# A two-way GRU scan over an image: r from v and -u, h on GpSimd, 64x64 products

## The chip, the cores and the metric

The kernel runs on all 8 cores of one Trainium2 chip. Each core takes one image of the batch; the cores exchange nothing. The time is that of the slowest core, in microseconds of the device. The median of three runs of the kernel before is 497.82 us (497.0 to 498.63).

## The reference, cut to what matters

```python
# x: 8 images, 192 channels, 128 x 128 pixels; D = 64
y = group_norm(x)                               # 32 groups of 6 channels
def scan(seq):                                  # along the rows or the columns, forward or reverse
    xg = (seq @ Wi.T + bi) @ W_ih.T + b_ih      # gates r, z, n of the input
    for t in range(128):
        hr, hz, hn = split(h @ W_hh.T + b_hh)
        r = sigmoid(xr + hr); z = sigmoid(xz + hz)
        n = tanh(xn + r * hn)
        h = (1 - z) * n + z * h
    return h @ Wo.T + bo                        # for every step
out = x + (right(y) + down(y) + left(y) + up(y)) / 4
```

## The kernel before

**Layout.** Everything is fp32. Channels lie on partitions, pixels along the free axis. The 64 hidden channels of two opposite directions share one 128-partition buffer: c = 0 is right (partitions 0 to 63) with left (64 to 127), c = 1 is down with up. A step of one c handles 128 lines of pixels, so each instruction of the scan is 128x128. For 64 channels to stay in their half, the weights of the gates are block-diagonal 128x128 matrices. Opposite directions meet in the middle of the image, where the two halves of h of c = 1 are exchanged once (`turn_h`, step 64). The image is folded: the upper half of the pixels in partitions 0 to 63, the lower half backwards in 64 to 127.

**Stages.** (1) SyncE loads x, the channels 0 to 127 as `x_low`, the 64 upper ones as `x_high`, and VectorE takes their statistics. (2) Projection: for each of 16 pairs of 512-pixel tiles, TensorE multiplies `x_low` (L395) and `x_high` (L402) with weights that hold the norm and Wi; ScalarE writes `seq`, the projected image (L305), VectorE `xn`, the input part of the n gate (L600). (3) The scan: 128 steps. (4) The output: TensorE multiplies the sum of the four directions' h (`hsum`) with Wo (L511), VectorE adds to x (L658), SyncE and ScalarE issue the stores. `x_low` and `x_high` are kept on the core from stage 1 for that sum.

**One step t of one c in the scan.** TensorE adds up in PSUM: the bias of n (L450, one bf16 product), the input's product for r on top of a bias row that ScalarE has written to PSUM (`br`, L299), the input's product for z, and the products of the old h for r, n and z (L464, in that order). ScalarE takes r = sigmoid (L316), z (L320). VectorE forms t1 = r times n's h part (L607), t2 = t1 + xn (L613); ScalarE n = tanh (L324); VectorE u = (z - 1) n (L618). GpSimd forms v = z h (L264), VectorE h = v - u (L628). GpSimd adds h to `hsum` (L272) off to the side. The two c's alternate.

**What sets the order.** Each engine runs its list in the order it is written, and waits for semaphores. TensorE's list for a step is h products of c = 0, input products of c = 1 for the same step, input products of c = 0 for the next, h products of c = 1. The wait for `h_ready` stands before all three h products, the wait for the rewritten bias row before the input's r product, the wait for z's evacuation before the input's z product. ScalarE's list: r of c = 0, n of c = 1 of the step before, the bias row of c = 0, z and n of c = 0, r, bias row, z of c = 1. VectorE and GpSimd alternate in the same manner. `keep_busy` (L373) issues products with no use ahead of stages.

## Time and profile before

| what | value |
|---|---|
| median of three runs | 497.82 us |
| the profiled execution | 495.9 us |
| its span on core 1, the slowest | 494.1 us |
| TensorE products busy, weight loads busy | 87%, 79% |
| VectorE, ScalarE, GpSimd busy | 72%, 55%, 49% |
| first product of the scan, first product of the output, at | 118.4 and 450.4 us |
| sigmoid of r, z; tanh; bias row (L316, L320, L324, L299) | 273, 356, 262, 279 ns |
| t1, t2, u, h on VectorE (L607, L613, L618, L628) | 300, 293, 292, 285 ns |
| v and the sum on GpSimd (L264, L272) | 457, 462 ns |
| bytes moved, read from and written to memory | 13.73 and 12.58 MB |

Busy shares are the part of the span in which an engine had at least one instruction running; instructions of one engine overlap in the records, so mean times count can exceed the busy time. A product in fp32 shows as two passes, each with its own weight load. The chain that ended last is followed back from the last instruction, each step to what released it.

### The profile page before, as it was taken

To read this page: it belongs to the slowest core of one execution; us is meant where nothing else is said; L and a number is where in the kernel's file an instruction comes from. 1 tells how busy PE (TensorE), PEld (TensorE's weight loads), DVE (VectorE), ACT (ScalarE), POOL (GpSimd) and SP (SyncE) were. 2 spreads that over 40 slices of the span, in tenths; PEclk is the share of its full clock that TensorE was granted. 3 is DMA by queue.
4 is the path that set the end of the run, shared out by engine and by line. 5 is a ranking of instruction groups with operands and counts; after the bars stand their busy time and mean duration, and the time that the engine had idled before them with its cause. 6 is when DMAs were issued, how large, how long until landed. Compare 5 with 4: busy or idle time off the path is not lost.

```text
span 494.1 us, 10526 instructions; the slowest of 8 cores (486.7 to 494.1 us)
## 1 busy us (share of the span) xinstructions
PE 428.9 (87%) x3426; PEld 389.9 (79%) x3426; DVE 357.3 (72%) x1180; ACT 272.5 (55%) x1060; POOL 240.0 (49%) x527
## 2 busy tenths in 40 slices
PE   0000699998999999999999999999999999998993
PEld 0000676667999999999999999999999999995551
DVE  0646844445888888888888878878888887885993
ACT  1000014445777777777777777777777777771000
POOL 0100032001677777667677766766777676762000
PEclk9999989999999999999999999999999999998998
DMA  7999300000000000000000000000000000002998
GB/s 205 231 251 281 143 1 0 1 0 2 1 3 0 3 1 3 2 2 0 3 2 1 3 1 1 1 3 1 3 1 2 1 2 3 1 1 80 328 332 284
DMA packets 9735, 26.99 MB, mean 55 GB/s; under 512 B 1360, under 2 KB 1360, under 8 KB 8400
## 3 DMA queue, kind: packets, MB, share of 16 engines
q1 hardware_dynamic: 5808, 18.88, 13.5%
q10 hardware_dynamic: 3872, 7.45, 4.8%
q8 instruction: 27, 0.44, 0.4%
q14 instruction: 28, 0.23, 0.2%
HBM read 13.73 MB, written 12.58 MB: 53 GB/s over the span
## 4 chain that ended last, share of the span: by engine, by line
PE 84%; DMA 7%; DVE 4%; SPq 2%; ACT 1%; issue 0%; DVEq 0%
PE bank L464 36%; PE bank L454 14%; PE bank L460 12%; DMA x_high<-x 7%; PE bank L511 7%; PE bank L395 6%; PE bank L402 4%; PE bank L450 3%; DVE hsum L547 2%; PE bank L373 1%; SPq L221 1%; SPq L217 1%; DVE x_low L658 0%; ACT seq L305 0%; ACT r L316 0%
## 5 line engine op out<-in xcount | busy, mean ns | idle before, releaser
L464 PE MATMUL bank<-h,wts 128*128 128x128 f32 x1530 | 201.9, 281 | 0.3 <-DVE h L628 0.3
L464 PEld LDWEIGHTS bank<-h,wts 128*128 128x128 f32 x1530 | 189.9, 191 | 1.5 <-DVE h L628 0.5
L264 POOL TENSOR_TENSOR v<-z,h 128x128 f32<-128x128 f32 x255 | 116.4, 457 | 120.1 <-ACT z L320 120.1
L272 POOL TENSOR_TENSOR hsum<-hsum,h 128x128 f32<-128x128 f32 x256 | 118.2, 462 | 20.9 <-DVE h L628 3.2
L454 PE MATMUL bank<-seq,wts 128*128 128x128 f32 x512 | 113.6, 302 | 0.0
L316 ACT ACTIVATE r<-bank 128x128 f32<-128x128 f32 x256 | 69.8, 273 | 63.9 <-PE bank L464 63.9
L607 DVE TENSOR_TENSOR bank<-bank,r 128x128 f32<-128x128 f32 x256 | 76.7, 300 | 37.9 <-ACT r L316 3.8
L460 PE MATMUL bank<-seq,wts 128*128 128x128 f32 x512 | 99.2, 274 | 1.5 <-ACT seq L305 1.5
L320 ACT ACTIVATE z<-bank,bz 128x128 f32<-128x128 f32 x256 | 91.0, 356 | 0.2 <-PE bank L464 0.2
L618 DVE SCALAR_TENSOR_TENSOR bank<-z,bank 128x128 f32<-128x128 f32 x256 | 74.7, 292 | 17.8 <-ACT bank L324 0.7
L454 PEld LDWEIGHTS bank<-seq,wts 128*128 128x128 f32 x512 | 77.0, 190 | 3.7
L460 PEld LDWEIGHTS bank<-seq,wts 128*128 128x128 f32 x512 | 77.0, 188 | 1.9 <-ACT seq L305 1.9
L613 DVE TENSOR_TENSOR bank<-xn,bank 128x128 f32<-128x128 f32 x256 | 75.0, 293 | 4.5
L628 DVE TENSOR_TENSOR h<-v,bank 128x128 f32<-128x128 f32 x256 | 72.8, 285 | 4.6
L324 ACT ACTIVATE bank<-bank 128x128 f32<-128x128 f32 x256 | 67.1, 262 | 12.9 <-DVE bank L613 1.2
L299 ACT ACTIVATE bank<-br 128x128 f32<-128x128 f32 x256 | 71.3, 279 | 4.0
L305 ACT ACTIVATE seq<-bank,bseq 64x512 f32<-64x512 f32 x32 | 21.8, 682 | 79.6 <-DVE bxn L594 53.8
L450 PE MATMUL bank<-bias_ones,bias_rows 128*128 128x128 bf16 x256 | 55.8, 218 | 0.1
L373 PE MATMUL bank<-wts 128*128 128x128 f32 x70 | 12.7, 358 | 39.6 <-DVE hsum L547 38.1
L373 PEld LDWEIGHTS bank<-wts 128*128 128x128 f32 x70 | 11.8, 263 | 40.0 <-DVE hsum L547 38.3
L600 DVE TENSOR_SCALAR xn<-bank,bxn 64x512 f32<-64x512 f32 x32 | 24.2, 755 | 24.0 <-PE bank L402 23.5
L511 PE MATMUL bank<-hsum,wts 64*128 64x256 f32 (+1 forms) x256 | 35.2, 409 | 0.0
(65 smaller groups left out, 225.8 us busy)
## 6 DMA issues: line engine op xcount, KB each, us to landing
x_low<-x SPq DMA_DIRECT2D x6, 1024.0 KB, 35.5
x_high<-x SPq DMA_DIRECT2D x8, 512.0 KB, 24.6
out<-x_low SPq DMA_DIRECT2D x16, 256.0 KB, 4.5
out<-x_low ACTq DMA_DIRECT2D x16, 256.0 KB, 4.2
out<-x_high SPq DMA_DIRECT2D x16, 128.0 KB, 4.3
out<-x_high ACTq DMA_DIRECT2D x16, 128.0 KB, 4.2
x_low<-x SPq DMA_DIRECT2D x3, 512.0 KB, 12.0
hsum<-prologue_weights ACTq DMA_DIRECT2D x1, 576.0 KB, 8.1
```

Source lines behind the costliest of these rows:

```text
L264: pool.tensor_tensor(v[:, c, :], z[:, c, :], h_before(t, c), ALU.mult).then_inc(v_ready[c], 1)
L272: pool.tensor_tensor(px, px, lanes_of(h[:, c, t % 2, :], c), ALU.add).then_inc(h_added[c], 1)
L299: act.activation(r_ps[c][:, 0:N], br[:, :], ACT.Identity).then_inc(br_written[c], 1)
L320: act.activation(z[:, c, :], z_ps[c][:, 0:N], ACT.Sigmoid, bias=bz[:, 0:1]).then_inc(z_ready[c], 1)
L450: pe.matmul(hn_ps[c][:, 0:N], bias_rows[:, :], bias_ones[:, :], start=True, stop=False, skip_group_check=True)
L454: pe.matmul(lanes_of(r_ps[c][:, 0:N], c), wx[:, 0, :], line_of(seq, c, t), start=False, stop=False, skip_group_check=True)
L460: pe.matmul(lanes_of(z_ps[c][:, 0:N], c), wx[:, 1, :], line_of(seq, c, t), start=True, stop=False, skip_group_check=True).then_inc(x_read[ ...
L464: pe.matmul(ps[:, 0:N], wh[:, gate, :], h_before(t, c), start=False, stop=True, skip_group_check=True).then_inc(ready, 1)
L607: dve.tensor_tensor(n_ps[c][:, 0:N], hn_ps[c][:, 0:N], r[:, c, :], ALU.mult).then_inc(t1_ready[c], 1)
L613: dve.tensor_tensor(t1, line_of(xn, c, t), t1, ALU.add).then_inc(t2_ready[c], 1)
L618: dve.scalar_tensor_tensor(out=n_ps[c][:, 2 * N:3 * N], in0=z[:, c, :], scalar=1.0, in1=n_ps[c][:, N:2 * N], op0=ALU.subtract, op1=ALU.mult)\
L628: dve.tensor_tensor(h[:, c, t % 2, :], v[:, c, :], n_ps[c][:, 2 * N:3 * N], ALU.subtract)\
```

## The change

Four things change together. **The recurrence is split:** since h = v - u, the h part of r is the product of v with the weights minus the product of u with them; `v_r` and `u_r` replace the product with h (`wr_minus` holds the negated weights). n and z still use h. **Engines swap:** GpSimd forms h, VectorE forms v, right before u. Each c's instructions stand together in the lists of ScalarE and VectorE. z goes to PSUM, u and n to SBUF. **Products become 64x64:** each gate product is two, one for each half. Those of h, u and v go from a half to the same half. The input and the bias go from one half to the other (`seq` is written with its halves exchanged), so they use the other two quarters of the array; semaphores now order products in different quarters into one bank (`r_has_x`, `n_has_bias`, `z_has_x`). The bias product is fp32 instead of bf16 and waits for nothing of its own. **The projected image is kept twice,** by rows (`seq_rows`) and by columns (`seq_cols`), so that each line is read contiguously; ScalarE turns it (`turn_seq`) in the projection. The room comes from `x_high`, which now lies in `hsum` and is read again from memory into freed parts of the two images from step 96 on. `hsum` is cleared in 16 pieces behind the projection.

```diff
+        AGAIN_STEP = 3 * T // 4
+
+        def x_high_again(pair):
+
+            if pair < PAIRS // 2:
+                return tile_of(seq_rows, PAIRS // 2 + pair)
+            return tile_of(seq_cols, pair - PAIRS // 4)
...
         r_ps, z_ps = bank[0:2], bank[2:4]
         hn_ps = bank[4:6]
-        n_ps = bank[6:8]
+        t_ps = bank[6:8]
+        z = [hn_ps[c][:, N:2 * N] for c in range(2)]
...
+            for c in range(2):
+                sp.wait_ge(r_has_x[c], 2 * AGAIN_STEP)
+                sp.wait_ge(z_has_x[c], 2 * AGAIN_STEP)
+            for pair in range(PAIRS):
+                for k in range(2):
+                    there = slice(k * HALF + pair * TILE, k * HALF + (pair + 1) * TILE)
+                    sp.dma_start(x_high_again(pair)[HALVES[k]], x_px[P:C, there]).then_inc(high_again, 16)
...
-            def make_v(t, c):
-
-                pool.wait_ge(z_ready[c], t + 1)
-                if turned(t, c):
-                    pool.wait_ge(h_was_turned, 2)
-                pool.tensor_tensor(v[:, c, :], z[:, c, :], h_before(t, c), ALU.mult).then_inc(v_ready[c], 1)
+            for k in range(PAIRS // 2, PAIRS):
+                pool.wait_ge(projected, 2 * (k + 1))
+                for tile in (k, PAIRS - 1 - k):
+                    pool.memset(tile_of(hsum, tile), 0.0).then_inc(hsum_cleared, 1)
+
+            def make_h(t, c):
+
+                pool.wait_ge(u_ready[c], t + 1)
+                pool.tensor_tensor(h[:, c, t % 2, :], v[:, c, :], u[:, c, :], ALU.subtract).then_inc(h_made_or_added, 1)
...
+                pool.wait_ge(h_made_or_added, h_added(t, c) - 2 if t < T - 1 or not c else h_added(t, c) - 1)
                 px = line_of(hsum, c, t)
-                pool.tensor_tensor(px, px, lanes_of(h[:, c, t % 2, :], c), ALU.add).then_inc(h_added[c], 1)
-
+                pool.tensor_tensor(px, px, lanes_of(h[:, c, t % 2, :], c), ALU.add).then_inc(h_made_or_added, 1)
+
+            pool.wait_ge(hsum_cleared, PAIRS)
...
-                    pool.wait_ge(hsum_cleared, 1)
+                make_h(t, 0)
                 if t > 0:
                     add_h(t - 1, 1)
+                make_h(t, 1)
                 add_h(t, 0)
-                make_v(t, 1)
             add_h(T - 1, 1)
...
+            def turn_seq(pair):
+
+                act.wait_ge(seq_by_act, 2 * (pair + 1))
+                rows = tile_of(seq_rows, pair).rearrange("p (a q) -> p q a", a=TILE_ROWS)
+                cols = seq_cols[:, :].rearrange("p (q a) -> p q a", a=D)[:, :, pair * TILE_ROWS:(pair + 1) * TILE_ROWS]
+                act.activation(cols, rows, ACT.Identity).then_inc(seq_turned, 1)
...
-                act.activation(tile_of(seq, m // 2)[HALVES[m % 2]], proj_ps[m % 4][LOW, :], ACT.Identity,
+                act.activation(tile_of(seq_rows, m // 2)[HALVES[1 - m % 2]], proj_ps[m % 4][LOW, :], ACT.Identity,
                                bias=bseq[LOW, 0:1]).then_inc(seq_by_act, 1)
+                if m % 2 and m > 1:
+                    turn_seq(m // 2 - 1)
...
+            turn_seq(PAIRS - 1)
...
             def gate_z(t, c):
-                act.wait_ge(pre_z[c], t + 1)
-                act.activation(z[:, c, :], z_ps[c][:, 0:N], ACT.Sigmoid, bias=bz[:, 0:1]).then_inc(z_ready[c], 1)
+                if t == 0:
+                    act.wait_ge(z_has_x[c], 2)
+                else:
+                    act.wait_ge(pre_z[c], t)
+                act.wait_ge(t1_ready[c], t + 1)
+                act.activation(z[c], z_ps[c][:, 0:N], ACT.Sigmoid, bias=bz[:, 0:1]).then_inc(z_ready[c], 1)
 
...
+                act.activation(n_gate[:, c, :], t_ps[c][:, 0:N], ACT.Tanh).then_inc(n_ready[c], 1)
...
             for t in range(T):
-                gate_r(t, 0)
-                if t > 0:
-                    gate_n(t - 1, 1)
-                if t + 1 < T:
-                    write_br(t + 1, 0)
-                gate_z(t, 0)
-                gate_n(t, 0)
-                gate_r(t, 1)
-                if t + 1 < T:
-                    write_br(t + 1, 1)
-                gate_z(t, 1)
-            gate_n(T - 1, 1)
+                for c in range(2):
+                    if turned(t, c):
+                        turn_h()
+                    gate_r(t, c)
+                    if t + 1 < T:
+                        write_br(t + 1, c)
+                    gate_z(t, c)
+                    gate_n(t, c)
...
+                pe.matmul(by_rows(proj_ps[m % 4]), scaled_low[:, :],
+                          natural(x_low, TILES - 1 - pair if back else pair, back), start=True, stop=False,
+                          skip_group_check=True)
...
                 pe.wait_ge(br_written[c], t + 1)
-                pe.matmul(lanes_of(r_ps[c][:, 0:N], c), wx[:, 0, :], line_of(seq, c, t), start=False, stop=False,
-                          skip_group_check=True)
+                for here, there in (HALVES, HALVES[::-1]):
+                    pe.matmul(seq_lanes(r_ps[c][:, 0:N], c)[there], wx[here, 0, here], seq_line(c, t)[here],
+                              start=False, stop=False, skip_group_check=True).then_inc(r_has_x[c], 1)
+
+            def b_n(t, c):
+                for here, there in (HALVES, HALVES[::-1]):
+                    pe.matmul(hn_ps[c][there, 0:N], bias_row[here, :], bias_ones[here, :], start=True, stop=False,
+                              skip_group_check=True).then_inc(n_has_bias[c], 1)
...
+                for k, (here, there) in enumerate((HALVES, HALVES[::-1])):
+                    if k == 1:
+
+                        pe.wait_ge(r_has_x[c], 2 * (t + 1))
+                    pe.matmul(seq_lanes(z_ps[c][:, 0:N], c)[there], wx[here, 1, here], seq_line(c, t)[here],
+                              start=True, stop=False, skip_group_check=True).then_inc(z_has_x[c], 1)
+
+            def of_h(ps, weights, what):
+                for lanes in HALVES:
+                    last = pe.matmul(ps[lanes, 0:N], weights[lanes], what[lanes], start=False, stop=True,
+                                     skip_group_check=True)
+                return last
+
+            def of_gate(ps, gate, what):
+                for lanes in HALVES:
+                    last = pe.matmul(ps[lanes, 0:N], wh[lanes, gate, lanes], what[lanes], start=False, stop=True,
+                                     skip_group_check=True)
+                return last
+
+            def v_r(t, c):
+                if not turned(t, c):
+                    pe.wait_ge(v_ready[c], t)
+                    of_gate(r_ps[c], 0, v[:, c, :])
+
+            def u_r(t, c):
+
+                pe.wait_ge(u_ready[c], t)
                 if turned(t, c):
                     pe.wait_ge(h_was_turned, 2)
-                h_part(r_ps[c], 0, t, c, pre_r[c])
-                h_part(hn_ps[c], 2, t, c, pre_n[c])
-                h_part(z_ps[c], 1, t, c, pre_z[c])
...
+                    of_gate(r_ps[c], 0, h_turned[:, :]).then_inc(pre_r[c], 1)
+                else:
+                    of_h(r_ps[c], wr_minus, u[:, c, :]).then_inc(pre_r[c], 1)
+
+            def h_n(t, c):
+
+                pe.wait_ge(h_made_or_added, h_made(t - 1, c))
+                pe.wait_ge(n_has_bias[c], 2 * (t + 1))
+                of_gate(hn_ps[c], 2, h_before(t, c)).then_inc(pre_n[c], 1)
+
+            def h_z(t, c):
+                pe.wait_ge(z_has_x[c], 2 * (t + 1))
+                of_gate(z_ps[c], 1, h_before(t, c)).then_inc(pre_z[c], 1)
...
+            for t in range(1, T):
+                for c in range(2):
+                    then, other = (t, 1) if c == 0 else (t + 1, 0)
+                    u_r(t, c)
+                    if then < T:
+                        x_r(then, other)
+                    b_n(t, c)
+                    h_n(t, c)
+                    h_z(t, c)
+                    if then < T:
+                        x_z(then, other)
+                        v_r(then, other)
...
+                for k in range(2):
+                    to = slab_of(tile_of(xn, m // 2), k)[HALVES[m % 2]].rearrange("p (b i j) -> p i b j", i=2, j=2)
+                    ps = slab_of(proj_ps[m % 4], k)[HIGH].rearrange("p (i b j) -> p i b j", i=2, j=2)
+                    dve.tensor_scalar(to, ps, bxn[HIGH, 0:1], None, ALU.add).then_inc(seq_by_dve, 1)
...
+            def make_v(t, c):
+
+                dve.wait_ge(z_ready[c], t + 1)
+                dve.tensor_tensor(v[:, c, :], z[c], h_before(t, c), ALU.mult).then_inc(v_ready[c], 1)
...
             def make_u(t, c):
 
                 dve.wait_ge(n_ready[c], t + 1)
-                dve.scalar_tensor_tensor(out=n_ps[c][:, 2 * N:3 * N], in0=z[:, c, :], scalar=1.0,
-                                         in1=n_ps[c][:, N:2 * N], op0=ALU.subtract, op1=ALU.mult)\
-                   .then_inc(u_ready[c], 1)
-
...
+                dve.scalar_tensor_tensor(out=u[:, c, :], in0=z[c], scalar=1.0, in1=n_gate[:, c, :], op0=ALU.subtract,
+                                         op1=ALU.mult).then_inc(u_ready[c], 1)
...
+                for c in range(2):
+                    make_t1(t, c)
+                    make_t2(t, c)
+                    make_v(t, c)
+                    make_u(t, c)
```

## Rows read from the trace of the kernel before

**Rows 1.** The page: its first line.

```profile
span 494.1 us, 10526 instructions; the slowest of 8 cores (486.7 to 494.1 us)
```

**Rows 2.** The page: what slices of 12.4 us moved, and the chain by engine.

```profile
GB/s 205 231 251 281 143 1 0 1 0 2 1 3 0 3 1 3 2 2 0 3 2 1 3 1 1 1 3 1 3 1 2 1 2 3 1 1 80 328 332 284
...
PE 84%; DMA 7%; DVE 4%; SPq 2%; ACT 1%; issue 0%; DVEq 0%
```

**Rows 3.** Timeline of scan steps: start us, us, engine line operation [idle before].

```profile
119.50 0.28 ACT L316 ACTIVATE r<-bank 128x128 f32<-128x128 f32 x1 [1.19 <-PE bank L464]
...
200.12 0.28 ACT L316 ACTIVATE r<-bank 128x128 f32<-128x128 f32 x1 [0.48 <-PE bank L464]
200.43 0.28 ACT L299 ACTIVATE bank<-br 128x128 f32<-128x128 f32 x1
200.43 0.30 DVE L607 TENSOR_TENSOR bank<-bank,r 128x128 f32<-128x128 f32 x1
200.65 0.35 ACT L320 ACTIVATE z<-bank,bz 128x128 f32<-128x128 f32 x1
200.77 0.29 DVE L613 TENSOR_TENSOR bank<-xn,bank 128x128 f32<-128x128 f32 x1
...
201.08 0.46 POOL L264 TENSOR_TENSOR v<-z,h 128x128 f32<-128x128 f32 x1 [0.23 <-ACT z L320]
201.09 0.26 ACT L324 ACTIVATE bank<-bank 128x128 f32<-128x128 f32 x1
...
201.27 0.28 ACT L299 ACTIVATE bank<-br 128x128 f32<-128x128 f32 x1
...
201.41 0.28 DVE L618 SCALAR_TENSOR_TENSOR bank<-z,bank 128x128 f32<-128x128 f32 x1
...
444.44 0.27 ACT L316 ACTIVATE r<-bank 128x128 f32<-128x128 f32 x1
```

**Rows 4.** Chain in order of time, one step of the scan: start, us, what.

```profile
171.86 1.42 PE bank L464 x12
173.27 0.06 PE bank L450
...
173.84 0.06 PE bank L450
```

**Rows 5.** Chain in order of time, projection and first step of the scan.

```profile
107.53 2.01 PE bank L395 x8
109.55 1.11 PE bank L402 x8
...
119.18 0.67 PE bank L464 x6
```

**Rows 6.** Timeline of the end of the scan, one direction left.

```profile
445.35 0.28 DVE L628 TENSOR_TENSOR h<-v,bank 128x128 f32<-128x128 f32 x1
...
445.68 0.74 PEld L464 LDWEIGHTS bank<-h,wts 128*128 128x128 f32 x6 [0.48 <-DVE h L628]
...
446.21 0.28 ACT L316 ACTIVATE r<-bank 128x128 f32<-128x128 f32 x1 [0.47 <-PE bank L464]
...
447.81 0.29 DVE L628 TENSOR_TENSOR h<-v,bank 128x128 f32<-128x128 f32 x1
```

**Rows 7.** Windows in the last part: PE, PEld, DVE, ACT, POOL, clock, DMA, GB/s.

```profile
450.50:451.50 1.00, 1.00 (x6) 0.81 (x8) 0.00 (x0) 0.00 (x0) 0.00 (x0) 0.50 0.00 0
452.13:453.18 1.05, 1.05 (x10) 0.47 (x8) 0.94 (x2) 0.00 (x0) 0.00 (x0) 1.00 0.00 0
```

**Rows 8.** Groups by line and form: busy us, mean ns, idle before.

```profile
L464 PEld LDWEIGHTS bank<-h,wts 128*128 128x128 f32 x1530 | 189.9, 191 | 1.5 <-DVE h L628 0.5
...
L264 POOL TENSOR_TENSOR v<-z,h 128x128 f32<-128x128 f32 x255 | 116.4, 457 | 120.1 <-ACT z L320 120.1
...
L305 ACT ACTIVATE seq<-bank,bseq 64x512 f32<-64x512 f32 x32 | 21.8, 682 | 79.6 <-DVE bxn L594 53.8 <-PE bank L402 25.4
...
L511 PEld LDWEIGHTS bank<-hsum,wts 64*64 64x64 f32 x128 | 7.5, 131 | 8.5 <-issue 5.7
```

More of the change, by code:

```diff
@@ L288, in _ @@
             act.preload_act_table(ACT.Sigmoid)
-            act.wait_ge(bias_step, 7)
-            for k in range(3):
-                row = slice(32 * k, 32 * k + 1)
-                act.activation(bias_rows[row], bias_parts[row, k, :], ACT.Identity).then_inc(bias_step, 1)
             def write_br(t, c):
```

209 lines of the change are left out of this document (92 added, 117 removed).

## The prediction, made before the changed kernel was run

> **What bounds the kernel now.** I read the spans of the cores first, then the page's slices and its chain by engine, then the chain in order of time inside the scan, and last the timeline of one step. The cores lie within 1.5% of each other; core 1 is the slowest and is the one profiled, 494.1 us of span in an execution of 495.9 us, against a median of 497.82 us over three runs [rows 1]. TensorE holds 84% of the chain that ended last, nearly all of that in the scan and the products on either side [rows 2]. The first sigmoid of r starts at 119.50 us and the one of the last step, same direction, at 444.44 us: 127 steps in 324.9 us, 2.559 us each [rows 3]. Inside a step the chain never leaves TensorE: 12 passes of h products (1.42), then for each direction a bias product (0.06) and the input's products for r and z, 0.57 from one bias product to the next: 1.42 + 2 x 0.57 = 2.56 [rows 4]. So the scan, two thirds of the time, is bound by TensorE's passes. An fp32 product is two passes of 128 columns, 0.112 us each where nothing is late (six in 0.67) [rows 5].
>
> Behind that stands a second limit, close by. When only one direction is left, at the end, nothing competes for TensorE: h starts at 445.35, the next h of that direction at 447.81, 2.46 us later [rows 6]. A step is thus 2.46 us of dependent work even with free engines, and 2.56 with TensorE full. Freeing TensorE alone would give back 0.10 x 127 = 12.7 us; the change also reroutes the dependent work, so that must be added up anew.
>
> **The new products.** For a direction and a step the old kernel has 5 fp32 products of full width and one bf16. The new one has 7 gate products (r from v, r from -u, n, z, two of the input, one bias, now fp32), each split into two 64x64 tiles: 28 short passes. Products from h, v and u use the two diagonal tiles, input and bias the two off-diagonal ones. What a short pass costs: two tiles of different row halves run side by side in this trace. Eight passes of 256 columns take 2.01 us at full width and 1.11 at 64 rows [rows 5], and eight of 64x64 in the last part fit into 1.05, the gap to the next form included (the row counts their eight loads) [rows 7]; per column pair of passes that is the slot of one full pass. So a pair of tiles costs what one full product cost, 2 x 0.112 = 0.224 us.
>
> Whether the diagonal and the off-diagonal pair also run side by side no row shows. Bounds: if they do, the diagonal pair is the busier one with four products, 4 x 0.224 = 0.90 us for a direction, 1.79 for a step; if they don't, 7 x 0.224 = 1.57, 3.14 for a step. I take the first. The nearest row is that of tiles with different rows, where two different streams of moving data and two weight loads proceed at once with no loss [rows 7]. Then TensorE no longer bounds the scan, and dependent work does.
>
> The Trainium skill (TensorEngine Tiling (Array Packing), Tiling Modes) calls the 64x64 mode four independent tiles that load and multiply in parallel; no row here shows more than two, and by it a step is at least 1.79 us of TensorE. The same skill (TensorE: Matmul & The Clock Gate, Part 3) holds that matmuls start and end strictly in program order. Both passes of a tile stand together in the program, so by that rule the second pass of a tile would hold back everything behind it, and a step would be the 3.14 us of the second bound.
>
> **Hops between engines.** r starts, then t1 0.31 later, t2 0.34 later, n 0.32 later, u 0.32 later (of the times to 10 ns; I use 0.33, 0.33 and 0.31) [rows 3]. After n ScalarE starts its next instruction 0.17 later (201.09 to 201.27). The bias row is rewritten 0.31 after r's start and takes 0.28 [rows 3]. From the end of h (445.35 + 0.28) to the sigmoid behind its product (446.21) are 0.58 us, 0.05 of them before the weight load starts [rows 6]. A 64-column load is 0.06 shorter than a 128-column one (131 against 191 ns) [rows 8], so this hop is 0.53 with tiles. POOL starts v 0.08 after z ends and works 0.457 us on it [rows 3, 8]; h moves from VectorE (0.286) to POOL, and I give it v's 0.457. The z gate's result moves to PSUM and v to VectorE: VectorE and ScalarE have four instructions for a direction as before: even without any overlap 8 x 0.30 = 2.4 and, by 0.28, 0.28, 0.35 and 0.26, 2 x 1.17 = 2.34 of a step [rows 3]. POOL has 4 x 0.46 = 1.84. None of these bounds.
>
> **The new dependent work.** Three circles can set the step.
>
> (a) Through u: u ends, u's product 0.53, r 0.31, t1, t2 0.33, n 0.33, u 0.31 + 0.30 to its end: 2.11. This is what the split shortens; before it was 2.46.
>
> (b) Through h on POOL: u ends, 0.08 + 0.457 to h's end, product for n 0.53, t1 to t2 0.33, to n 0.33, to u 0.31, u 0.30: 2.34. The h product for n can't be shortened by the split, and it now comes later than r's.
>
> (c) Through the bias, in TensorE's written order. For a direction it is: u's r product, the input's r product **of the other direction**, the bias product, the h product for n, which waits for the bias product **by a semaphore** (other tiles, so order doesn't guard it), then z, input z, v. The input's r product waits until ScalarE has rewritten that direction's bias row, which follows that direction's sigmoid. Everything behind the waiting instruction stands: bias, n, z, the other direction's z and v. Round: t1 to t2 0.33, t2 to n 0.33, n to the other direction's r 0.17 (ScalarE's queue), r to the rewrite 0.31, the rewrite 0.28, 0.05 + 0.055 until the input's first pass, 0.224 until the bias product's first pass, 0.112 to its second, 0.275 to that one's end, 0.05 + 0.055 to n's first pass, 0.12 + 0.275 + 0.04 to t1. Sum 0.33 + 0.33 + 0.17 + 0.31 + 0.28 + 0.105 + 0.224 + 0.387 + 0.105 + 0.435 = 2.68. (0.275 is the part of the hop of rows 6 left after its waits, load and two passes: 0.58 - 0.05 - 0.11 - 0.11 - 0.04.) The bias product was free of this before: bf16, one pass of 0.06, same tiles, no semaphore [rows 4].
>
> The longest is (c), 2.68 against 2.559: 0.12 x 127 = 15.4 us more. The wait of TensorE on its own product has no row; from below it is 0 (the circle is then 2.63), from above a whole hop instead of its parts, 0.1 more (2.78). I take VectorE's 0.05, the nearest.
>
> **Outside the scan.** Projection: the same columns in products of 512 instead of 2 x 256; 2.01 + 1.11 = 3.12 a pair, no change, at most 1 us either way for fewer loads [rows 5]. Evacuation: ScalarE adds a copy that turns 128x512 for each pair. A 64x512 costs 0.68 [rows 8]; with 0.68 to 1.4 for the strided copy it is at most 2.8 of the pair's 3.12, hidden, except after the last: two turns stand behind the last evacuation, 1.4 more, less the 0.67 of h products that the first step no longer has [rows 5]. VectorE writes xn in halves of 256, a little dearer than whole tiles and hidden in the same 3.12. POOL clears hsum piece by piece behind the projection; the last two pieces come after it, and the first h is due only after the two turns and a whole round of gates. The three bf16 parts of the bias fall away under the load. The second read of the upper channels is 4.2 MB, issued by SyncE from step 96 on; SyncE has nothing else queued until the end. At the 205 to 281 GB/s of the load it takes 15 to 21 us of the 80 left, where 0 to 3 GB/s move now [rows 2]. If that cover were lost it would cost as much at the end; nothing suggests it. The last part runs with its stores at 328 to 332 GB/s and keeps its products and bytes [rows 2]. Ends together: +1, between 0 and +3.
>
> **Sum.** 495.9 + 15.4 + 1 = 512.3 for an execution like the profiled one. The median lies 1.9 above that one, so 514.
>
> **Rivals.**
> *Only two tiles at a time.* Step 3.14 at least: 0.58 x 127 + 1 = 75, 573 us, and more if waits come on top. For: this trace never shows two column halves sharing rows. Against: two streams with different rows cost nothing.
> *Faster: the bias is ready when h is.* Place: the wait of n's h product. If the two input and bias products are done by the time h arrives (0.59 after u's end), circle (b) decides: 2.34, -0.22 x 127 + 1 = -27, 471 us. It decides from the point where (c) is more than 0.34 shorter than summed, and the kernel gets faster at all when it is 0.13 shorter. For: each overlap I left out (weights loaded while waiting, rewrite started earlier) shortens (c) alone. Against: nearly all of its parts are read off rows.
> *No change.* (c) at 2.55 to 2.57 by the low end of its waits.
> That the split isn't computed as it says has nothing for it.
> TensorE's clock: in the scan it was granted 1.00 and in the stretch from 450.5 only 0.50 after the thin work before it [rows 7]. Should the thinner stream of short passes get the half level, each 0.112 doubles and the four diagonal products of a direction alone take 1.79, 3.58 a step: above 600 us. Two in a hundred, left out.
>
> **Chances.** The forecast 0.57, its own range 504 to 528 (step 2.60 to 2.79). Two tiles at a time, or order holding them back, 0.18. Faster by (b), or by something between (b) and (c), 0.21. No change 0.04. The range takes in most of the faster case and the foot of the two-tile one: 468 to 575. Three runs tell 0.3% (1.5 us) from no change.
>
> **What would show it.** Right: in the waits, TensorE waits on itself at the h product for n, and its input r product waits on ScalarE's rewrite of the bias row; step length 2.68; TensorE's passes of line h and of the input lie on top of each other. A step of 3.1 with TensorE never idle shows the two-tile case. Wrong: a step under 2.55, POOL's h as the last to arrive at the n product, and r waiting for ScalarE's queue.

## The result, and the profile after

The changed kernel takes 546.27 us in the median (542.61 to 556.61, four runs) against 497.41 us before on the same chip (495.1 to 498.63, four runs): a ratio of 1.0964, 95% interval 1.0889 to 1.1038. One of the four, the 556.61, shows one die at a granted clock of 0.95 to 0.96 where the other cores and runs show 0.98 to 0.99, and is not in the ratio. The kernel is slower, as forecast, but by 49 us where 16.4 (15.4 + 1) were forecast. The profiled execution took 545.68 us with a span of 543.9 on core 5, which stands against the 495.9 and 494.1 of [rows 1].

The page of the changed kernel: its span, the GB/s of 40 slices, the chain by engine and by line, and three groups (line, engine, operation, count | busy us, mean ns | idle us before, and what ended it).

```profile
span 543.9 us, 18997 instructions; the slowest of 8 cores (533.8 to 543.9 us)
...
GB/s 210 201 225 258 117 1 0 0 0 3 4 2 4 2 3 4 3 3 3 2 4 2 3 3 3 3 3 2 3 52 184 83 3 3 3 2 21 308 312 290
...
PE 29%; DVE 22%; POOL 20%; ACT 9%; DMA 8%; issue 8%; SPq 2%; DVEq 1%; ACTq 0%; POOLq 0%
PE bank L520 11%; POOL h L300 10%; POOL hsum L306 10%; ACT bank L366 8%; DMA hsum<-x 8%; DVE bank L693 7%; DVE v L704 7%; PE bank L590 6%; PE bank L444 6%; DVE u L709 5%; PE bank L451 3%; DVE xn L628 2%; PE bank L509 1%; SPq L253 1%; SPq L249 1%
...
L520 PEld LDWEIGHTS bank<-h,wts 64*64 64x64 f32 x2024 | 112.8, 133 | 102.1 <-POOL hsum L306 98.3
L366 ACT ACTIVATE bank<-bank,bz 128x128 f32<-128x128 f32 x256 | 87.6, 342 | 106.3 <-DVE bank L693 102.9
...
L693 DVE TENSOR_TENSOR bank<-bank,r 128x128 f32<-128x128 f32 x256 | 76.6, 299 | 50.2 <-PE bank L520 41.1
```

TensorE's 84% of the chain [rows 2] have become 29%, and POOL, VectorE and ScalarE share the rest: the scan is no longer a full TensorE but a round of waits. ScalarE stood idle for 103 us ahead of z (L366), waiting for t1 (L693). The GB/s show the second read of the upper channels (52, 184, 83) under the scan, and the stores at 308 to 312 in the last part, which is no longer than before (-0.2 us, below).

Where the 49.8 us of span went, from ScalarE's timeline on core 5 (start us, us, engine line operation [idle before <- what ended it]; L358 is r):

```profile
122.54 2.03 ACT L335 ACTIVATE seq_cols<-seq_rows 128x512 f32<-128x512 f32 x2
125.19 0.28 ACT L358 ACTIVATE r<-bank 128x128 f32<-128x128 f32 x1 [0.62 <-PE bank L494]
...
494.42 0.27 ACT L358 ACTIVATE r<-bank 128x128 f32<-128x128 f32 x1
```

The first r starts at 125.19 us (119.50 before), the last at 494.42 (444.44): 5.7 us ahead of the scan, 369.2 - 324.9 = 44.3 in it, -0.2 behind it. The scan's mean step is 369.2 / 127 = 2.907 us against 2.559 [rows 3]. The typical step (the median distance between two r's of one direction, the same on all eight cores within 0.003) is 2.857 against 2.545: 0.312 x 127 = 39.6. The other 4.7 are a few irregular steps, below.

One round of a typical step in the timeline of core 5, from t1 to the next t1 of the same direction (the other direction's rows between them are left out):

```profile
300.12 0.30 DVE L693 TENSOR_TENSOR bank<-bank,r 128x128 f32<-128x128 f32 x1
...
300.46 0.29 DVE L699 TENSOR_TENSOR bank<-xn,bank 128x128 f32<-128x128 f32 x1
...
300.79 0.28 ACT L370 ACTIVATE n_gate<-bank 128x128 f32<-128x128 f32 x1
...
300.96 0.27 ACT L358 ACTIVATE r<-bank 128x128 f32<-128x128 f32 x1
...
301.26 0.28 ACT L327 ACTIVATE bank<-br 128x128 f32<-128x128 f32 x1
...
301.60 0.33 PE L494 MATMUL bank<-seq_cols,wts 64*64 64x128 f32 x2
301.63 0.27 PE L520 MATMUL bank<-v,wts 64*64 64x128 f32 x1
...
301.70 0.30 PE L514 MATMUL bank<-u,wr_minus 64*64 64x128 f32 x2
...
301.87 0.39 PE L499 MATMUL bank<-bias_ones,bias_row 64*64 64x128 f32 x4
...
302.41 0.19 PEld L520 LDWEIGHTS bank<-h,wts 64*64 64x64 f32 x3 [0.40 <-POOL hsum L306]
...
302.44 0.33 PE L520 MATMUL bank<-h,wts 64*64 64x128 f32 x2 [0.18 <-POOL hsum L306]
...
302.98 0.30 DVE L693 TENSOR_TENSOR bank<-bank,r 128x128 f32<-128x128 f32 x1
```

Read downwards this is circle (c) of the prediction: t1 (L693), t2, n (L370), the other direction's r (L358), the rewrite of its bias row (L327), the input's r product (L494), the bias product (L499), the h product for n (L520), and t1 again, 2.86 us later. The row of the load of the h product names `POOL hsum L306` as what ended its wait; h itself (L300) was ready 0.48 us earlier. A wait for several semaphores is put down to the one that came last by the profile, and the chain of waits follows that name over GpSimd. An experiment settles which it was.

### The profile page after: what moved, and what is told of

Same layout as the page of the kernel before. It is cut to its first block, busy times and chain, and to the rows that moved or that the text cites. A ratio compares the mean times of both kernels' runs of the same rounds, so it can differ in the third digit from the quotient of the medians.

```text
span 543.9 us, 18997 instructions; the slowest of 8 cores (533.8 to 543.9 us)
## 1 busy us (share of the span) xinstructions
PE 419.2 (77%) x7616; PEld 314.5 (58%) x7616; DVE 376.7 (69%) x1212; ACT 295.0 (54%) x1075; POOL 233.9 (43%) x539
## 4 chain that ended last, share of the span: by engine, by line
PE 29%; DVE 22%; POOL 20%; ACT 9%; DMA 8%; issue 8%; SPq 2%; DVEq 1%; ACTq 0%; POOLq 0%
PE bank L520 11%; POOL h L300 10%; POOL hsum L306 10%; ACT bank L366 8%; DMA hsum<-x 8%; DVE bank L693 7%; DVE v L704 7%; PE bank L590 6%; PE bank L444 6%; DVE u L709 5%; PE bank L451 3%; DVE xn L628 2%; PE bank L509 1%; SPq L253 1%; SPq L249 1%
## 5 line engine op out<-in xcount | busy, mean ns | idle before, releaser
L520 PE MATMUL bank<-h,wts 64*64 64x128 f32 x2024 | 167.1, 280 | 47.6 <-POOL hsum L306 44.7
L300 POOL TENSOR_TENSOR h<-v,u 128x128 f32<-128x128 f32 x256 | 116.7, 456 | 152.7 <-DVE u L709 152.7
L520 PEld LDWEIGHTS bank<-h,wts 64*64 64x64 f32 x2024 | 112.8, 133 | 102.1 <-POOL hsum L306 98.3
L366 ACT ACTIVATE bank<-bank,bz 128x128 f32<-128x128 f32 x256 | 87.6, 342 | 106.3 <-DVE bank L693 102.9
L306 POOL TENSOR_TENSOR hsum<-hsum,h 128x128 f32<-128x128 f32 x256 | 118.1, 461 | 0.1
L693 DVE TENSOR_TENSOR bank<-bank,r 128x128 f32<-128x128 f32 x256 | 76.6, 299 | 50.2 <-PE bank L520 41.1
L520 PE MATMUL bank<-v,wts 64*64 64x128 f32 x1012 | 105.8, 272 | 0.0
L514 PE MATMUL bank<-u,wr_minus 64*64 64x128 f32 x1012 | 105.5, 271 | 0.0
L499 PE MATMUL bank<-bias_ones,bias_row 64*64 64x128 f32 x1024 | 100.1, 272 | 0.0
L704 DVE TENSOR_TENSOR v<-bank,h 128x128 f32<-128x128 f32 x255 | 74.4, 292 | 35.8 <-ACT bank L366 0.8
L327 ACT ACTIVATE bank<-br 128x128 f32<-128x128 f32 x256 | 71.9, 281 | 8.1
L709 DVE SCALAR_TENSOR_TENSOR u<-bank,n_gate 128x128 f32<-128x128 f32 x256 | 74.0, 289 | 0.0
L370 ACT ACTIVATE n_gate<-bank 128x128 f32<-128x128 f32 x256 | 71.0, 278 | 0.0
L358 ACT ACTIVATE r<-bank 128x128 f32<-128x128 f32 x256 | 69.5, 272 | 2.4 <-PE bank L514 1.1
L520 PEld LDWEIGHTS bank<-v,wts 64*64 64x64 f32 x1012 | 70.6, 134 | 0.5
L514 PEld LDWEIGHTS bank<-u,wr_minus 64*64 64x64 f32 x1012 | 70.8, 134 | 0.0
L499 PEld LDWEIGHTS bank<-bias_ones,bias_row 64*64 64x64 f32 x1024 | 64.9, 134 | 0.0
L494 PE MATMUL bank<-seq_cols,wts 64*64 64x128 f32 x512 | 56.7, 298 | 3.4 <-ACT seq_cols L335 3.4
L509 PE MATMUL bank<-seq_cols,wts 64*64 64x128 f32 x512 | 56.8, 296 | 0.0
```

The source lines that it names most:

```text
L300: pool.tensor_tensor(h[:, c, t % 2, :], v[:, c, :], u[:, c, :], ALU.subtract).then_inc(h_made_or_added, 1)
L306: pool.tensor_tensor(px, px, lanes_of(h[:, c, t % 2, :], c), ALU.add).then_inc(h_made_or_added, 1)
L327: act.activation(r_ps[c][:, 0:N], br[:, :], ACT.Identity).then_inc(br_written[c], 1)
L366: act.activation(z[c], z_ps[c][:, 0:N], ACT.Sigmoid, bias=bz[:, 0:1]).then_inc(z_ready[c], 1)
L499: pe.matmul(hn_ps[c][there, 0:N], bias_row[here, :], bias_ones[here, :], start=True, stop=False, skip_group_check=True).then_inc(n_has_bia ...
L509: pe.matmul(seq_lanes(z_ps[c][:, 0:N], c)[there], wx[here, 1, here], seq_line(c, t)[here], start=True, stop=False, skip_group_check=True). ...
```

## The experiments

Each kernel is the changed one with one edit, unless said otherwise. Steps are typical steps as defined above.

| kernel | us | before | ratio, 95% interval | step |
|---|---|---|---|---|
| no_sum | 545.81 | 499.25 | one run | 2.857 |
| diagonal_only | 662.83 | 499.25 | one run | 3.804 |
| bias_first | 521.58 | 499.25 | one run | 2.650 |
| no_bias_product | 497.93 | 499.25 | 0.9975, 0.9939 to 1.001 | 2.479 |
| wait_order | 523.28 | 500.33 | 1.0486, 1.0421 to 1.0551 | 2.704 |
| no_bias_waits | 506.60 | 500.33 | 1.0146, 1.0055 to 1.0237 | 2.559 |
| before_no_bias | 504.19 | 500.33 | 1.0104, 1.0019 to 1.019 | 2.597 |
| bias_diagonal | 488.15 | 500.33 | 0.9779, 0.9719 to 0.984 | 2.424 |
| diag_r_first | 485.99 | 498.98 | 0.9743, 0.9685 to 0.9801 | 2.408 |
| diag_layout | 488.90 | 498.98 | 0.9803, 0.9749 to 0.9856 | 2.425 |
| diag_no_split | 518.17 | 498.89 | 1.0378, 1.0296 to 1.046 | 2.646 |

**no_sum.** Who does TensorE wait for?

```diff
                 make_h(t, 0)
-                if t > 0:
-                    add_h(t - 1, 1)
                 make_h(t, 1)
-                add_h(t, 0)
-            add_h(T - 1, 1)
```

> Edit: GpSimd leaves out the sum over directions (h is not added to hsum), so the output lacks the scan's part; h is formed as before. Theory A: the step stays within 0.02 of 2.857, because h is ready long before the bias product is. Theory B (TensorE waits for the sum): the sum's 0.46 leaves each half step, step 2.4 or less, 490 us.

Nothing moved: 2.857. The waits of TensorE in 200 to 300 us (who, for whom: us, times, longest), first of the changed kernel, then of this one:

```profile
PE bank L520 <- POOL hsum L306: 12.6, 68, 0.2
```

```profile
PE bank L516 <- PE bank L495: 13.1, 70, 0.3
```

With GpSimd's sum gone the same wait, 13 us in some 70 times, is put down to the bias product (L495 here, L499 in the changed kernel). The page's chain of no_sum has POOL at 0% and TensorE at 77%, at the same length of step. So POOL's share of the page's chain was a name and not a cause.

**diagonal_only.** Are four tiles at once real? Here input and bias also go from a half to the same half.

```diff
-                for here, there in (HALVES, HALVES[::-1]):
+                for here, there in zip(HALVES, HALVES):
```

(in `x_r`, `b_n` and `x_z`, and `seq` written without the exchange)

> Edit: the projected image is written without the exchange of its halves, and input and bias products go from a half to the same half, so that all 14 tile products of a direction share the two diagonal tiles. If four tiles really run at once in the changed kernel, this takes it away: 7 x 0.22 = 1.53 us of passes for a direction plus the waits inside the list, step 3.1 to 3.9, 580 to 680 us. If the four tiles gained nothing, 2.86 and 546.

Three rows of its timeline:

```profile
300.12 0.28 PEld L494 LDWEIGHTS bank<-seq_cols,wts 64*64 64x64 f32 x4
...
300.33 0.28 PEld L499 LDWEIGHTS bank<-bias_ones,bias_row 64*64 64x64 f32 x4
...
300.98 0.44 PEld L520 LDWEIGHTS bank<-h,wts 64*64 64x64 f32 x8 [0.37 <-issue]
```

Now products follow one another every 0.22 us, and a step is 3.804. That is TensorE's list alone: seven products of 0.218 us and the wait of 0.37 ahead of the h product make 1.90 us for a direction. The second pair of tiles is thus worth 0.95 us a step: it does run at the same time. In the changed kernel's timeline above it is also seen directly: the input product (L494) starts at 301.60, ahead of u's (L514, 301.70) and of the last pass of v's (L520, 301.63), though both stand before it in TensorE's list.

**bias_first.** The bias product stands ahead of the input's r product, and so no longer behind the rewrite.

```diff
                     u_r(t, c)
+                    b_n(t, c)
                     if then < T:
                         x_r(then, other)
-                    b_n(t, c)
                     h_n(t, c)
```

> Edit: in TensorE's list the bias product of n stands ahead of the other direction's input product for r; all else as changed. Theory A (the step of 2.857 us is the round r, rewrite of the bias row, input product for r, bias product, the wait for it, n's h product, t1, t2, n, next r): the bias product no longer waits behind the input's, so its 0.27 until its first pass, 0.11 of the second pass, 0.27 to the end and 0.15 for the double wait leave the round, and h on GpSimd is late next: step 2.45 to 2.55, about 496 to 509 us. Theory B (TensorE waits for GpSimd, whose sum of h stands ahead of what n's product needs, as the profile's waits name it): no change, 2.86 and 546. Theory C (the diagonal tiles' queue of n, z, v, u products is full): no change.

The circle is broken in one place: 2.650, 0.207 less. That is less than expected. The product for n still waits through a semaphore and an extra instruction (wait_order, below, shows what that is), and the chain here is TensorE 63%, VectorE 13%. In its trace h is ready at 300.32 us and the last pass of the bias product starts at 300.06, but the extra instruction starts only at 300.56 and the load of the h product at 300.64. What holds it back that long, and with it the 2.650, stays open.

**no_bias_product.** The bias is added by VectorE in t1, there is no bias product.

```diff
-                    b_n(t, c)
...
-                dve.tensor_tensor(t_ps[c][:, 0:N], hn_ps[c][:, 0:N], r[:, c, :], ALU.mult).then_inc(t1_ready[c], 1)
+                dve.scalar_tensor_tensor(out=t_ps[c][:, 0:N], in0=hn_ps[c][:, 0:N], scalar=b_hh[:, 2:3],
+                                         in1=r[:, c, :], op0=ALU.add, op1=ALU.mult).then_inc(t1_ready[c], 1)
```

> Edit: no bias product for n; VectorE adds the bias in t1 = (h part + bias) r, the same number of instructions. Theory A: the round through the bias product is gone, h on GpSimd and the n product are what is left: step 2.35 to 2.45, about 482 to 496 us. Theory B: 2.86, 546 us. Theory C: 2.86 as well, since the four products on the diagonal tiles stay.

2.479, a little over the expected range. Without the bias product the changed kernel is back at the time before: 497.93 against 499.25, no difference that can be told. What sets the step is now the list of ScalarE together with t1:

```profile
300.06 0.27 ACT L358 ACTIVATE r<-bank 128x128 f32<-128x128 f32 x1
...
300.40 0.35 DVE L690 SCALAR_TENSOR_TENSOR bank<-bank,wts,r 128x128 f32<-128x128 f32 x1
...
300.85 0.34 ACT L366 ACTIVATE bank<-bank,bz 128x128 f32<-128x128 f32 x1 [0.21 <-DVE bank L690]
301.12 0.28 ACT L370 ACTIVATE n_gate<-bank 128x128 f32<-128x128 f32 x1
...
301.29 0.27 ACT L358 ACTIVATE r<-bank 128x128 f32<-128x128 f32 x1
```

r, t1 0.34 later, z 0.45 behind t1, n 0.27 behind z, the other direction's r 0.17 behind n: 1.23 us in these rows (1.24 in the median), two of them a step.

**wait_order.** An instruction that waits for two semaphores needs an extra instruction in front of it. The changed kernel names first the semaphore that comes early; the one named last goes to the extra instruction. The view of line 541 (the wait for `n_has_bias`) in 296 to 306 us:

```profile
L541 PEldq EVENT_SEMAPHORE  x7: 51/51/51, 296.6 to 305.2; - x7
```

Seven extra instructions of 51 ns, one for each time, each sitting between the bias product and the load of the h product. The edit only swaps:

```diff
-                pe.wait_ge(h_made_or_added, h_made(t - 1, c))
                 pe.wait_ge(n_has_bias[c], 2 * (t + 1))
+                pe.wait_ge(h_made_or_added, h_made(t - 1, c))
```

(and so `pre_n` ahead of `r_ready` at t1, `t1_ready` ahead of `pre_z` at z)

> The changed kernel with nothing but the order of waits turned round: where an instruction waits for two semaphores, the one that comes late is named first, so that the extra instruction that the second wait needs has passed early (TensorE's h product for n: n_has_bias first, then h_made; VectorE's t1: pre_n first, then r_ready; ScalarE's z: t1_ready first, then pre_z). Hmm on the h product: its late semaphore is the bias. Theory A (the circle through the bias rewrite sets the step, and the late wait of an extra instruction is on it twice: 0.10 us on TensorE, 0.05 to 0.07 on VectorE): step 2.857 falls by 0.10 to 0.17 to 2.69 to 2.76, time 526 to 535 us. Theory B (TensorE's stand between bias product and h product is not the extra instruction but the drain of its own product): step within 0.03 of 2.857, time 542 to 547.

2.704 and 523.28 us: 23 us less with no work removed, 0.153 x 127 = 19.4 of them in the typical step. Its timeline:

```profile
299.91 0.39 PE L501 MATMUL bank<-bias_ones,bias_row 64*64 64x128 f32 x4
...
300.39 0.14 PEld L522 LDWEIGHTS bank<-h,wts 64*64 64x64 f32 x2 [0.34 <-PE bank L501]
...
300.87 0.30 DVE L695 TENSOR_TENSOR bank<-bank,r 128x128 f32<-128x128 f32 x1
```

From the bias product's first pass to the h product's load are 0.48 us (0.54 before the edit), from the load to t1 0.48 (0.57): these two make up the 0.15. And 2.704 is within 0.03 of the 2.68 that the prediction had summed without any extra instruction. What ended the wait is now given as the bias product (L501).

**no_bias_waits.** no_bias_product with the same swap of waits.

```diff
-                dve.wait_ge(r_ready[c], t + 1)
                 dve.wait_ge(pre_n[c], t)
+                dve.wait_ge(r_ready[c], t + 1)
```

> no_bias_product (bias of n added by VectorE in t1) with the wait order of wait_order as well. Theory: with the bias gone the step of 2.479 is held by the dependent work through ScalarE's and VectorE's lists (t1, z, v, u), and z's wait for t1 costs an extra instruction of about 0.06 once for each direction; with it passed early the step is 2.40 to 2.45 and the time 489 to 495 us. If the extra instruction is off the circle: 2.48, 497 us.

A miss with the other sign: 2.559, 0.08 longer than without the swap.

```profile
300.47 0.27 ACT L358 ACTIVATE r<-bank 128x128 f32<-128x128 f32 x1
...
300.86 0.36 DVE L693 SCALAR_TENSOR_TENSOR bank<-bank,wts,r 128x128 f32<-128x128 f32 x1
...
301.25 0.34 ACT L368 ACTIVATE bank<-bank,bz 128x128 f32<-128x128 f32 x1 [0.19 <-DVE bank L693]
...
301.58 0.28 ACT L372 ACTIVATE n_gate<-bank 128x128 f32<-128x128 f32 x1
...
301.75 0.27 ACT L358 ACTIVATE r<-bank 128x128 f32<-128x128 f32 x1
```

z follows t1 0.06 sooner (0.39), but n stays 0.72 behind t1, since it waits for t2. And r to t1 is now 0.39 instead of 0.34 in these rows (0.384 and 0.345 in the median), which twice a step is the 0.08. My reading is that without the bias product the h product is done before r, so that r is the late one, and just that one was moved to the extra instruction. The swap is no rule of its own; which semaphore is late decides. diag_r_first, below, turns t1's waits back in another kernel.

**before_no_bias.** The same edit as no_bias_product on the kernel **before**.

```diff
-                pe.matmul(hn_ps[c][:, 0:N], bias_rows[:, :], bias_ones[:, :], start=True, stop=False,
-                          skip_group_check=True)
```

(and t1 as above)

> The kernel before without its bias product of n: the bias is added by VectorE in t1 (a scalar_tensor_tensor, about 0.365 us instead of 0.300). The bound read in the prediction: TensorE's passes, 2 x 0.06 fewer in a step of 2.56 would give 2.44, but the dependent work of 2.46 grows by 0.065 to 2.53. So step 2.50 to 2.55, time 490 to 497 us. If VectorE's or ScalarE's time has no part in it: 2.44 and 482 us. It also says whether a step like no_bias_product's 2.48 is owed to the split or to the missing bias.

Wrong: 2.597, not under 2.55. TensorE has two passes fewer, and the step grows by 0.05. A row of its page:

```profile
L451 PEld LDWEIGHTS bank<-seq,wts 128*128 128x128 f32 x512 | 76.9, 190 | 22.4 <-DVE bank L604 22.2
```

The load of the input's r product sits idle 22 us in the whole run until t1 ends, and t1 is 0.06 longer (359 ns against 300). The edit has a side effect as well: the wait for t1, which stood before the bias product, now stands with the wait for the rewritten bias row before the input's r product, so that this one got an extra instruction of 51 ns in each step of each direction (line 450). So fewer passes don't shorten the step when t1 grows: t1 stands in TensorE's round too. How much of the 0.05 is t1 and how much the extra instruction, and what fewer passes alone would give, this run doesn't separate. It does show that the 2.479 of no_bias_product is not owed to the missing bias product alone.

**bias_diagonal.** Bias on the diagonal tiles, in front of the h product for n in the same tiles (the order of a tile replaces the semaphore), ahead of the input's r product, with wait_order's swaps.

```diff
-                for here, there in (HALVES, HALVES[::-1]):
-                    pe.matmul(hn_ps[c][there, 0:N], bias_row[here, :], bias_ones[here, :], start=True, stop=False,
-                              skip_group_check=True).then_inc(n_has_bias[c], 1)
+                for here in HALVES:
+                    ins = pe.matmul(hn_ps[c][here, 0:N], bias_row[here, :], bias_ones[here, :], start=True,
+                                    stop=False, skip_group_check=True)
...
-                pe.wait_ge(n_has_bias[c], 2 * (t + 1))
```

> The changed kernel with the bias product on the diagonal tiles, where it stands in order ahead of the h product without a semaphore, and put ahead of the input's r product, plus the wait order of wait_order. Theory A (the wait of TensorE for its own bias product and the rewrite in front of it are what made the change slower): the circle through the bias is gone, the next one is through h on POOL, 2.34 by the prediction: step 2.35 to 2.45, time 483 to 495 us, faster than the kernel before. Rival (the step is held by POOL's h or by the engines' lists at about what bias_first showed, 2.65): 515 to 522 us.

2.424 and 488.15 us, faster than the kernel before, as expected. Three things differ here from the changed kernel (the tiles of the bias product, its place in the list, the order of waits at t1 and z), of which bias_first had the place alone (2.650) and wait_order the waits alone (2.704); no run has the tiles alone. The chain has moved to VectorE and ScalarE:

```profile
DVE 42%; PE 21%; ACT 19%; DMA 9%; issue 5%; SPq 2%; POOL 0%; DVEq 0%; POOLq 0%
```

**diag_r_first.** bias_diagonal with t1's waits turned back.

> bias_diagonal with the two waits of t1 turned back (r_ready on the instruction itself, pre_n on the extra instruction). In bias_diagonal the step of 2.424 is two times 1.212: r to t1 0.373, t1 to z 0.335, z to n 0.330, n to the other direction's r 0.174, and n's h product is finished before r, so r is now the late one and t1 reaches it through the extra instruction (0.373 instead of 0.31). Theory A (whichever semaphore is late pays if it is on the extra instruction): r to t1 0.31, step 2.30 to 2.40 (the round through h on POOL, 2.34 to 2.40, takes over), 477 to 486 us. Theory B (the extra instruction costs nothing when r is late): 2.42, 488 us.

2.408: 0.016 a step less, just over its range of 2.30 to 2.40. Here the two semaphores come at nearly the same time, and the round through h on GpSimd sets the step. Its rows:

```profile
300.90 0.29 DVE L712 SCALAR_TENSOR_TENSOR u<-bank,n_gate 128x128 f32<-128x128 f32 x1
...
301.11 0.30 DVE L696 TENSOR_TENSOR bank<-bank,r 128x128 f32<-128x128 f32 x1
...
301.27 0.46 POOL L300 TENSOR_TENSOR h<-v,u 128x128 f32<-128x128 f32 x1 [0.35 <-DVE u L712]
...
301.77 0.19 PEld L524 LDWEIGHTS bank<-h,wts 64*64 64x64 f32 x3
...
302.08 0.29 DVE L712 SCALAR_TENSOR_TENSOR u<-bank,n_gate 128x128 f32<-128x128 f32 x1
...
302.33 0.30 DVE L696 TENSOR_TENSOR bank<-bank,r 128x128 f32<-128x128 f32 x1
```

From u to h are 0.371 us (300.90 to 301.27), from h to the load of its product 0.508 (to 301.77), from the load to t1 0.554 (to 302.33), and from t1 to u 0.975 (301.11 to 302.08, seen on the other direction): 2.408, the whole step. The page's chain names POOL with 0% and doesn't show this round. t1 to t1 of the other direction are 1.22 and 1.19 in turn. Against bias_diagonal the times overlap (481.13 to 487.76 and 486.92 to 489.13), so the gain of one over the other is seen in the step, not in the ratio. It is the fastest of all: 2.6% under the kernel before.

**diag_no_split.** Is the split what brings this gain? r's part from h again:

```diff
-                    u_r(t, c)
+                    pe.wait_ge(u_ready[c], t)
                     b_n(t, c)
                     if then < T:
                         x_r(then, other)
+                    h_r(t, c)
                     h_n(t, c)
                     h_z(t, c)
                     if then < T:
                         x_z(then, other)
-                        v_r(then, other)
```

> diag_r_first without the split: r's h part is one product with h again (h_r, right ahead of the product for n), the products with v and with -u are gone, h is still formed on GpSimd; the bias product waits for u_ready, which the product with u did before. Theory (with the bias out of the way the split is what keeps h on GpSimd affordable): the round through h now has r in it. From diag_r_first's rows: t1 to t2 0.333, to n 0.331, to u 0.311, to h 0.371, to the product 0.504, to r 0.48, to t1 0.31: 2.64 for a step, 0.23 x 127 = 30 us more than diag_r_first, about 515 us. Rival (the split buys nothing, ScalarE's list or the product for n decides as before): step 2.41 to 2.45, 486 to 491 us.

2.646, where the sum said 2.64. Its trace closes along the same round: t1 to u 0.975, u to h 0.371, h 0.455, 0.05 to the load, 0.485 to r, 0.311 to t1, 2.65 in all. The split is worth 0.24 x 127 = 30 us in this form.

**diag_layout.** The load.

```diff
         x_low = sb("x_low", [P, PX])
+        hsum = sb("hsum", [P, HALF])
         seq_rows = sb("seq_rows", [P, HALF])
...
-        hsum = sb("hsum", [P, HALF])
```

> bias_diagonal with hsum, which first receives the upper channels of x, placed right behind x_low in the memory of the core, as x_high was before the change; nothing else. It is for the load, which ends about 5 us later in every kernel of the changed kind (last statistics at 59 to 66 us against 52 to 57). Theory A (where the transfers write decides): the last statistics fall to 52 to 58 us and the time falls by 3 to 5 us against bias_diagonal, to 483 to 485. Theory B (it is something else): statistics and time unchanged, 487 to 489.

The last statistics, over eight cores, start at 58.8 us in the mean, against 60.4 in bias_diagonal, 60.3 in the changed kernel and 54.6 before; the other kernels of the changed kind lie between 59.3 and 61.3. The time doesn't move. Where this buffer lies explains 1.6 of the 5.8 us at most, and may explain nothing.

## Why the prediction was wrong

**TensorE before.** The prediction read TensorE as full, and that freeing it would give 0.10 a step. Its own rows held a doubt: twelve passes take 1.42 where 12 x 0.112 is 1.34, and the input stretch 0.57 where the passes make 0.51 [rows 4, 5]. before_no_bias, with two passes fewer and t1 0.06 longer, came out 0.05 longer a step, where the limits as read would have given 2.53. This didn't enter the sum, which rests on the circles.

**Tiles.** Right: a pair costs one full product (a product every 0.218 us in diagonal_only, 0.224 taken), and diagonal and off-diagonal pair run side by side. The Trainium skill's four independent tiles (TensorEngine Tiling (Array Packing), Tiling Modes) agree with the 2.857 against 3.804 of diagonal_only. The Trainium skill's rule that matmuls start strictly in program order (TensorE: Matmul & The Clock Gate, Part 3), by which the step would have been 3.14, doesn't hold between tiles here: L494 starts 0.10 us before L514, which stands ahead of it. The measurement decides.

**Which circle.** Right: (c), the one through the rewrite and the bias product in TensorE's list. bias_first and bias_diagonal broke it and took 0.21 and 0.43 off the step, the latter with reordered waits as well. The signs named beforehand fit too, except that the page gives POOL's name to TensorE's wait on itself.

**Its length: the step that failed.** Summed 2.68, measured 2.86. Term by term, from the timeline above, measured against predicted: t1 to t2 0.34 (0.33), to n 0.33 (0.33), to the other r 0.17 (0.17), to the rewrite 0.30 (0.31), to the input's load 0.34 (0.33), to the bias product 0.27 (0.28), to the h product's load 0.54 (0.44), to t1 0.57 (0.49). Six of eight agree to 0.01. The two that don't are the ones behind a second semaphore. The prediction had taken "VectorE's 0.05, the nearest" for TensorE's wait on its own product and 0.04 for t1's; it counted a wait and not the extra instruction that a second wait puts in. wait_order shows the size: 0.153 a step less, 2.704, 0.06 of it at TensorE's place and 0.09 at t1. The 0.04 by which TensorE's place is still longer than summed (0.48 against 0.44) belongs to the wait on its own product. The prediction's upper bound for this wait, 2.78, was for the TensorE place alone and too low with VectorE's beside it. The short step costs (2.857 - 2.68) x 127 = 22.5 us.

**Irregular steps.** Mean over typical: 0.014 x 127 = 1.8 us before, 0.050 x 127 = 6.4 after. The prediction carried the mean of before and gave them no term. The largest is the turn, now on ScalarE:

```profile
310.80 0.28 ACT L370 ACTIVATE n_gate<-bank 128x128 f32<-128x128 f32 x1
311.10 0.64 ACT L375 ACTIVATE h_turned<-h 64x128 f32<-64x128 f32 x2
312.36 0.28 ACT L358 ACTIVATE r<-bank 128x128 f32<-128x128 f32 x1 [0.62 <-PE bank L520]
```

r of c = 1 is 1.56 us behind n, where 0.17 is usual; the step there is 4.59 against 3.38 before. Behind it (window: us, PE, PEld, DVE, ACT, POOL busy, granted clock, DMA, GB/s):

```profile
300.00:310.00 10.00, 8.70 (x203) 7.22 (x196) 7.66 (x28) 6.99 (x29) 6.13 (x14) 1.00 0.01 3
310.00:314.00 4.00, 2.18 (x47) 1.46 (x41) 1.69 (x6) 2.16 (x9) 1.75 (x4) 0.94 0.01 2
314.00:317.00 3.00, 2.55 (x38) 2.10 (x38) 1.59 (x6) 1.78 (x8) 1.41 (x4) 0.50 0.02 5
317.00:320.00 3.00, 2.75 (x45) 2.38 (x41) 1.39 (x5) 1.11 (x4) 1.19 (x3) 0.50 0.00 0
```

TensorE had worked 2.18 of 4 us at the turn, and was then granted the half level, 1.2 GHz, for 6 us. From 314.12 to 318.61, r to r of c = 0, are 4.49 us. The prediction named the half level as a thing for the whole scan at two in a hundred; it came for a stretch of 6 us, worth 2.5 us. Its length differs from core to core: on core 2 the granted clock stays 1.00 behind the turn. The half level comes at the start of the scan too (a mean of 0.60 in 126 to 130 us on core 5, behind 0.59 us of work in 4), where the first two steps are 0.8 us longer together.

**Outside the scan.** +1 forecast, +5.5 measured (the slowest cores of the two; the first r of all eight is 4.7 later in the mean). Means over eight cores: the last statistics start at 54.6 us before and 60.3 after (+5.7), from there to the first projection -0.6, the projection 47.6 us against 49.7 (-2.1; products of 512 columns), from the last projection to the first r 5.8 against 4.1 (+1.7; the two turns, 2.03 us in the row above at 122.54). The second read and the last part came as said. What the prediction had not considered is the load. The same stretch on core 3, before and after:

```profile
15.00:25.00 10.00, 0.00 (x0) 0.00 (x0) 6.49 (x11) 0.92 (x3) 0.17 (x1) 1.00 1.02 229
25.00:35.00 10.00, 0.00 (x0) 0.00 (x0) 4.94 (x8) 0.00 (x0) 0.00 (x0) 1.00 1.00 229
```

```profile
15.00:25.00 10.00, 1.08 (x4) 0.89 (x4) 6.12 (x14) 0.00 (x0) 0.46 (x2) 1.00 1.02 197
25.00:35.00 10.00, 0.00 (x0) 0.00 (x0) 4.94 (x8) 0.00 (x0) 0.00 (x0) 1.00 1.03 193
```

The DMA engines are busy throughout in both (share 1.00 to 1.03), and move 229 GB/s before and 193 to 197 after, of the same 12.6 MB; over eight cores, in 15 to 45 us, the means are 268 and 234 GB/s. All kernels of the changed kind show a later end of the load (58.8 to 61.3 against 54.6), before_no_bias doesn't (its first r starts at 116.4 in the mean, 116.6 before, 121.3 after). diag_layout leaves little to where the buffer of the upper channels lies. The cause stays open.

**The sum again.** Forecast for this execution 512.3, measured 545.7: 33.4 more, of which 22.5 the length of circle (c), 6.4 irregular steps, 4.5 outside the scan. The chances for a faster kernel by (b) rested on (c) being overestimated; it was underestimated. (b) itself became visible in diag_r_first, at 2.41 where 2.34 had been summed, again with an extra instruction in it.

## What to carry to other kernels

Count instructions, not waits: where an instruction waits for two semaphores, one of them sits on an extra instruction ahead of it, worth 0.04 to 0.09 us here where that one was late. Put the late one on the instruction itself, and check which is late again after each edit (wait_order -23 us, no_bias_waits +9 against no_bias_product). A product of no use to the chain, here a constant bias, must not stand behind a wait that the chain needs, nor in tiles that need a semaphore to the next product: moved to its consumer's own tiles and out from behind the wait, together with the reordered waits, it turned a kernel 9.6% slower into one 2.6% faster. And believe a releaser that the page names only if its time fits; take it away once and look whether the wait moves.

## What the runs showed of the hardware that I had not expected

An extra wait takes 51 ns on TensorE's sequencer (L541) and 21 ns on VectorE's (L692), but swapping it out of the way gave 0.06 and 0.09 us (wait_order). A `scalar_tensor_tensor` that reads the h part from PSUM takes 355 to 359 ns where the `tensor_tensor` takes 299. Products of different tiles overtake each other (L494 and L514 above). And the load moved 13% fewer bytes per us in the mean of eight cores with the DMA engines busy throughout, for a reason that no run found.
